# One routed tile after each graph's step from step 22 on, token sums inside later steps, values and turned adjacency kept in DRAM

**Profiler page.** One profiled execution on the slowest core, in us unless ns is written; L12 is line 12 of the kernel. 1 busy time (PEld: TensorE's weight loads), 2 busy tenths in 40 slices (PEclk: granted clock), 3 DMA queues, 4 the chain that ended last, 5 costly groups with the idle time before them and its releaser, 6 DMA issues.

```text
span 1226.5 us, 28146 instructions
## 1 busy us (share of the span) xinstructions
PE 1110.4 (91%) x7123; PEld 980.8 (80%) x7123; DVE 910.3 (74%) x2584; ACT 583.4 (48%) x1634; POOL 637.1 (52%) x968
## 2 busy tenths in 40 slices
PE   3899996999999999999999999998689999999910
PEld 2667774888888888888888888887689999999910
DVE  6687775888888888888888888887367777777512
ACT  2666562444444444444444444444457676767600
POOL 3453332444444555555656554443357677777555
PEclk8999997999999999999999999999699999999965
DMA  6344420000000111111111110002256667666545
GB/s 162 112 124 143 125 78 17 20 26 26 26 26 26 43 38 47 42 45 44 44 43 47 40 45 26 26 26 94 71 182 199 225 198 220 204 221 207 169 121 161
DMA packets 103172, 114.63 MB, mean 93 GB/s; under 512 B 13068, under 2 KB 94440, under 8 KB 103144
## 3 DMA queue, kind: packets, MB, share of 16 engines
q1 hardware_dynamic: 99304, 103.81, 27.3%
q0 software_dynamic: 3840, 10.49, 2.8%
HBM read 87.53 MB, written 26.74 MB: 93 GB/s over the span
## 4 chain that ended last, share of the span: by engine, by line
PE 78%; DVE 7%; issue 6%; POOL 4%; DMA 2%; ACT 2%; POOLq 0%; DVEq 0%; SPq 0%; ACTq 0%
PE bank L88 21%; PE bank L89 20%; PE bank L90 20%; PE bank L1422 7%; DVE wsplit L1239 2%; PE bank L1337 2%; PE bank L1439 2%; DVE wsplit L1231 1%; PE bank L1323 1%; PE bank L1366 1%; POOL fy L671 1%; PE bank L1377 1%; DMA fy<-routed_y,fslot 1%; POOL rstd L329 1%; DVE stats L316 1%
## 5 line engine op out<-in xcount | busy, mean ns | idle before, releaser
L560 POOL TENSOR_TENSOR aT_lo<-aT,aT_hi 128x256 fp32r<-128x256 f32 x128 | 94.9, 741 | 253.3 <-ACT aT L787 252.9
L88 PE MATMUL bank<-wsplit,xT_lo 128*128 128x512 f32 x512 | 209.4, 409 | 0.0
L89 PE MATMUL bank<-wsplit,xT_hi 128*128 128x512 f32 x512 | 203.6, 398 | 0.0
L90 PE MATMUL bank<-wsplit,xT_hi 128*128 128x512 f32 x512 | 202.4, 395 | 0.0
L642 POOL TENSOR_TENSOR h_lo<-hf,h_hi 128x512 fp32r<-128x512 f32 x92 | 162.2, 1793 | 31.9 <-ACT hf L872 31.9
L782 ACT CAST aT_hi<-bank 128x256 fp32r<-128x256 f32 x192 | 71.6, 373 | 224.2 <-PE bank L1422 224.0
L1146 DVE SCALAR_TENSOR_TENSOR even<-bank,gw,even 128x256 f32<-128x256 f32 x320 | 153.4, 479 | 9.8 <-PE bank L90 3.2
L326 POOL TENSOR_SCALAR veps<-mv 128x1 f32<-128x1 f32 x151 | 34.0, 225 | 161.8 <-DVE mv L320 154.5
L90 PEld LDWEIGHTS bank<-wsplit,xT_hi 128*128 128x128 f32 x512 | 96.8, 189 | 23.6
L88 PE MATMUL bank<-gnn_hi,aT_lo 128*128 128x256 f32 x384 | 111.4, 290 | 2.1 <-POOL aT_lo L560 2.1
L88 PE MATMUL bank<-wsplit,h_lo 128*128 128x256 f32 x368 | 106.1, 288 | 6.1 <-DVE wsplit L1239 5.7
(11 more groups left out here) (193 smaller groups left out, 3225.5 us busy)
## 6 DMA issues: line engine op xcount, KB each, us to landing
wraw<-in_L_ffn_w_dram SPq DMA_DIRECT2D x46, 1024.0 KB, 5.6
xa<-in_x_dram SPq DMA_DIRECT2D x64, 128.0 KB, 2.1
xin<-in_x_dram SPq DMA_DIRECT2D x64, 128.0 KB, 2.0
out_dram<-xo SPq DMA_DIRECT2D x64, 128.0 KB, 1.7
routed_x<-zeros SPq DMA_DIRECT2D x46, 128.0 KB, 1.8
mx<-routed_x SPq DMA_DIRECT2D x23, 256.0 KB, 2.7
routed_y<-my SPq DMA_DIRECT2D x23, 256.0 KB, 5.8
adjin<-in_adj_dram SPq DMA_DIRECT2D x64, 64.0 KB, 1.8
```

What stands on the lines that cost most here:

```text
L88: pe.matmul(out, lhs_lo, rhs_hi, start=first, stop=False)
L89: pe.matmul(out, lhs_hi, rhs_lo, start=False, stop=False)
L90: return pe.matmul(out, lhs_hi, rhs_hi, start=False, stop=last)
L560: nc.gpsimd.tensor_tensor(aT_lo[l][:, :], aT[l][:, :], aT_hi[l][:, :].bitcast(F32), ALU.subtract).then_inc(sem(f"aT{l}_split"), 1)
```

**Old kernel.**

| | us |
|---|---|
| median of 3 runs (lowest, highest) | 1229.06 (1227.39, 1231.11) |
| the profiled execution: its own time | 1228.15 |
| its span in the trace | 1226.5 |
| TensorE busy, matmuls | 1110.4 (91%) |
| VectorE, ScalarE, GpSimd busy | 910.3, 583.4, 637.1 |

**Reference program.**

```python
x = x + L0_gnn(layernorm(x), adj, nodemask, Wqk, Wv)       # w = q . (adj @ k) / 16; softmax(w) over nodes, times v
x = x + L0_ffn(layernorm(x), W_gate, b_gate, W_thr, ...)   # 8 dense experts, softmax gate less a threshold
x = x + L1_gnn(layernorm(x), adj, W1, b1, W2, b2, W3, b3)  # 3 layers: adj @ (h @ W) + b, relu after two
x = x + L1_ffn(layernorm(x), weights, indices, w1, w2)     # 8 routed experts of 256 -> 1024 -> 256, top 2

# L1_ffn, on the first T = 2048 tokens (16 graphs) as sorted by expert:
h = gelu(xg @ w1[e]);  y = h @ w2[e]
out = zeros((T, 256)).at[token_ids].add(weight * y)
```

**Change tried.** The 64 steps stay as they are in the order of their work, but from step 22 to step 43 every engine follows its part of step g with its part of a tile: TensorE does layer 1 of tile g-21 and layer 2 of the tile before. Tile 0's first layer follows step 21. The tiles have split weights of their own (`msplit`); PSUM banks are shared, and TensorE waits at each border between step and tile until the banks have been read. The scatter moves to steps 3 to 18 and takes its rows from SBUF. The sums of the 16 routed graphs are done in steps 47 to 62, one graph in each, with the gather one step ahead. The first stage stores values and turned adjacency in DRAM, and each step loads them again. The diff, cut to its core:

```diff
+    vd = nc.dram_tensor("values", [B, P, D], F32)
+    td = nc.dram_tensor("turned_adj", [B, P, P], F32)
...
-        m1h, m1l = (wsplit[:, i * HW:(i + 1) * HW].rearrange("p (k n) -> p k n", k=KD) for i in range(2))
+        m1h, m1l = (msplit[:, i * HW:(i + 1) * HW].rearrange("p (k n) -> p k n", k=KD) for i in range(2))
...
-        HIGH_FROM, LOW_FROM = 6, 8
+        HIGH_FROM, LOW_FROM = 8, 10
+        BEFORE = TT + 6
+        AFTER = BEFORE + TILES - 1
...
+        def tile_of(g):
+
+            return g.plus(1 - BEFORE)
+
+        def steps_with_tiles(eng, step):
+
+            for n in range(BEFORE, BEFORE + 2):
+                step(Graph(n, n // 2, n % 2))
+            pairs_of_graphs(eng, step, BEFORE + 2, AFTER - 2)
+            for n in range(AFTER - 2, AFTER):
                 step(Graph(n, n // 2, n % 2))
 
...
+            def stash(g):
+                sp.wait_ge(sem("adjT_kept"), g.n + 1)
+                sp.dma_start(td[bass.ds(g.n, 1)].rearrange("o p d -> (o p) d"), adjT_st[g.slot][:, :]).then_inc(
+                    sem(f"stashed{g.slot}"), 16)
+                sp.wait_ge(sem("v_kept"), g.n + 1)
+                sp.dma_start(vd[bass.ds(g.n, 1)].rearrange("o p d -> (o p) d"), v_st[g.slot][:, :]).then_inc(
+                    sem(f"stashed{g.slot}"), 16)
...
             def load2(g):
                 wait_from(sp, sem("x1_ready"), g.n - 1)
+                sp.dma_start(vin[g.par][:, :], vd[bass.ds(g.n, 1)].rearrange("o p d -> (o p) d")).then_inc(
+                    sem(f"x_in{g.par}"), 16)
                 sp.dma_start(xin[g.par][:, :], x[bass.ds(g.n, 1)].rearrange("o p d -> (o p) d")).then_inc(
                     sem(f"x_in{g.par}"), 16)
+
+            def load_adj(g):
+                wait_from(sp, sem("agg2_done"), g.n - 1)
+                sp.dma_start(adjTs[g.par][:, :], td[bass.ds(g.n, 1)].rearrange("o p d -> (o p) d")).then_inc(
+                    sem(f"adjT_in{g.par}"), 16)
 
...
+            def step_and_tile(g):
+                step(g)
+                j = tile_of(g)
+                if has_next(j, 1):
+                    load_w1(j.n + 1)
+                if has_next(j, 2):
+                    load_rows(j.n + 2)
+                load_w2(j.n)
+                store_tile(j.plus(-1))
+
...
+            def step_and_sum(g, load=True):
+                step(g, load)
+                t = g.n - COMBINE - 1
+                store_sum(t)
+                if not isinstance(t, int) or t + 1 < TT:
+                    load_x3(t + 1)
+
+            step_and_sum(Graph(COMBINE + 1, COMBINE // 2, 1))
+            pairs_of_graphs(sp, step_and_sum, COMBINE + 2, B - 4)
...
+            def scatter(g):
+
+                own_wait(pool, (sem("scattered"), g.n * (16 * TOP)))
+                nc.gpsimd.tensor_copy(sidx[:, :], slot_i[:, bass.ds(g.n * TOP, TOP)]).then_inc(sem("sidx_ready"), 1)
+                own_wait(pool, (sem("x3_ready"), g.n + 1), (sem("sidx_ready"), g.n + 1))
                 for k in range(TOP):
                     nc.gpsimd.indirect_dma_start(
                         out=xg[:, :], out_offset=bass.IndirectOffsetOnAxis(ap=sidx[:, k:k + 1], axis=0),
-                        in_=sx[:, :], in_offset=None).then_inc(sem("scattered"), 16)
-
...
+            def gather(t):
+
+                own_wait(pool, (sem("fy_in"), t.n * (16 * TOP)), (sem("f2"), t.n - 1))
+                nc.gpsimd.tensor_copy(fslot[:, :], slot_i[:, bass.ds(t.n * TOP, TOP)]).then_inc(sem("gidx_ready"), 1)
+                own_wait(pool, (sem("gidx_ready"), t.n + 1))
+                for k in range(TOP):
+                    nc.gpsimd.indirect_dma_start(
+                        out=fy[t.par][k][:, :], out_offset=None, in_=yg[:, :],
+                        in_offset=bass.IndirectOffsetOnAxis(ap=fslot[:, k:k + 1], axis=0)).then_inc(sem("fy_in"), 16)
...
+            def step_and_tile(g):
+                step(g)
+                j = tile_of(g)
+                if has_next(j, 2):
+                    rstd_rows(j.n + 2)
+                split_h(j)
...
+            def keep_y(g):
+                act.wait_ge(sem("layer2_done"), g.n + 1)
+                wait_from(act, sem(f"y_out{g.par}"), g.half * 16)
+                nc.scalar.copy(my[g.par][:, :], bank[1][:, :]).then_inc(sem("y_ready"), 1)
+
+            def step_and_tile(g):
+                step(g)
+                j = tile_of(g)
+                split_w2(j.n - 1)
+                gelu(j)
+                if has_next(j, 1):
+                    prepare(j.n + 1)
+                keep_y(j.plus(-1))
+
...
                 if nxt:
                     gate_end(new)
+                if summed:
+                    add_first(g.plus(-COMBINE - 1))
                 combine(g, 3)
+                if summed:
+                    add_second(g.plus(-COMBINE - 1))
...
+            def norm_rows(j):
+                rows_stats(j)
+                rows_apply(j)
+
+            def rows_stats(j):
+                dve.wait_ge(sem("rows_in"), (j + 1) * 16)
+                for h in range(HALVES):
+                    norm_stats(dve, mx[:, h * D:(h + 1) * D], LNM[h], f"m{h}", j)
...
+            def low_w2(j, last_tile=False):
+                for q in range(2):
+                    dve.wait_ge(sem("w2_hi"), j * 2 + (q + 1))
+                    lo = W2_AT[last_tile] + HW + q * HW // 2
+                    last = nc.vector.tensor_tensor(msplit[:, lo:lo + HW // 2],
+                                                   wraw[:, HW + q * HW // 2:HW + (q + 1) * HW // 2],
+                                                   msplit[:, lo - HW:lo - HW // 2].bitcast(F32), ALU.subtract)
+                last.then_inc(sem("w2_split"), 1)
+
+            def step_and_tile(g):
+                step(g)
+                j = tile_of(g)
+                if has_next(j, 2):
+                    rows_stats(j.n + 2)
+                low_w2(j.n - 1)
+                if has_next(j, 1):
+                    prepare(j.n + 1)
+                if has_next(j, 2):
+                    rows_apply(j.n + 2)
...
                     pe.wait_ge(sem("d_normed"), g.n + 1)
-                    pe.wait_ge(sem("adjTs_ready"), g.n + 1)
...
+                    experts(g, 0, 0)
                 turn_gw(g)
...
+            def banks_to_tile(n):
+
+                pe.wait_ge(sem("bias_kept"), n + 1)
+                pe.wait_ge(sem("gwT_split"), n + 1)
+                pe.wait_ge(sem("gneg_ready"), n + 2)
+                pe.wait_ge(sem("combined"), n * 9 + 2)
+
+            def banks_to_graph(j):
+
+                pe.wait_ge(sem("gelu"), (j + 1) * (KF // 2))
+                pe.wait_ge(sem("m_split"), min(j + 2, TILES) if isinstance(j, int) else j + 2)
+                wait_from(pe, sem("y_ready"), j)
+
+            def tile(g, j):
+                banks_to_tile(g.n)
+                layer1(j.n, [0, 1])
+                pe.wait_ge(sem("combined"), g.n * 9 + 8)
+                layer1(j.n, [2, 3])
+                if has_next(j, 1):
+                    turn_tile(j.n + 1)
+
+            def step_and_tile(g):
+                j = tile_of(g)
+                banks_to_graph(j.n - 1)
+                step(g, begin=True, ahead=False)
+                tile(g, j)
+                pe.wait_ge(sem("hid0_ready"), g.n)
+                layer2(j.plus(-1))
...
+            banks_to_graph(TILES - 1)
+            step(Graph(AFTER, AFTER // 2, AFTER % 2), begin=True)
+            pe.wait_ge(sem("hid0_ready"), AFTER)
+            layer2(Graph(TILES - 1, (TILES - 1) // 2, (TILES - 1) % 2))
+            pe.wait_ge(sem("y_ready"), TILES)
+            step(Graph(AFTER + 1, AFTER // 2, 1))
+            pairs_of_graphs(pe, step, COMBINE, B - 2)
+            step(Graph(B - 2, B // 2 - 1, 0))
...
```

More of the change, by code:

```diff
@@ L179, in build @@
         xa = [sb(f"xa{i}", [P, D], F32, phase1) for i in range(4)]
+        v_st = [sb(f"v_st{i}", [P, D], F32, phase1) for i in range(4)]
+        adjT_st = [sb(f"adjT_st{i}", [P, P], F32, phase1) for i in range(4)]
         phase1.close()
@@ L193, in build @@
         xin = [sb(f"xin{i}", [P, D]) for i in range(2)]
+        vin = [sb(f"vin{i}", [P, D]) for i in range(2)]
         stats = sb("stats", [P, 6])
@@ L201, in build @@
         rstdb = sb("rstdb", [P, 1])
+        statsm = [sb(f"statsm{i}", [P, 6]) for i in range(HALVES)]
+        mvm = [sb(f"mvm{i}", [P, 2]) for i in range(HALVES)]
+        vepsm = [sb(f"vepsm{i}", [P, 1]) for i in range(HALVES)]
+        rstdm = [sb(f"rstdm{i}", [P, 1]) for i in range(HALVES)]
         minus_half = sb("minus_half", [P, 1])
@@ L228, in build @@
         prow = sb("prow", [B, P])
[L230 to L233, removed]
         late = ExitStack()
+        msplit = sb("msplit", [P, 4 * KD * F], F32R, late)
         mx = sb("mx", [P, HALVES * D], F32, late)
@@ L242, in build @@
         my = [sb(f"my{i}", [P, HALVES * D], F32, late) for i in range(2)]
[L244 to L248, removed]
+        fx = sb("fx", [P, D], F32, late)
```

(188 more changed lines are left out.)

273 lines of the change are left out of this document (74 added, 199 removed).

**Outcome.** New time over old: 1.0561, so slower.

The kernel takes 1297.97 us (1296.27 to 1298.09) against 1228.22 us before: 5.6% slower, a ratio of 1.0561 with a 95% interval of 1.0539 to 1.0583. The span of the profiled execution is 1296.3 us.

A forecast was written before the change was run, and what follows sets the result against it. The prediction took TensorE to bound the kernel, with only its idle time removable: 1229 - 77 (idle) + 3 (sums) + 10 (last layers) + 3 (first loads) + 4 (stores) + 31 (tiles) = 1203 us, stated as 1205, range 1175 to 1235.

The forecast's parts named there:

- 3 for later first loads: At the end of stage one: the first loads of values wait for that end, 3 us.
- the term of 4 us: In stage one: its new stores of values and turned adjacency cost 4 us, an estimate.
- the forecast sum: Whole kernel: 1229 - 77 + 3 + 10 + 3 + 4 + 31 = 1203 us, stated as 1205.
- 77 us of idle time: TensorE idle time to go: 10.5 us between steps and tiles, 8.4 among tiles, 58.4 behind 1160 us.
- 10 for the last graph's layers: At the kernel's end: the last graph's layers drain without other work beside them, 10 us.
- 31 for the tiles: In the 22 steps with a tile: new waits cost 31 us in all against the tile stage's present waits.
- 1.4 us a tile: Steps with a tile: late layer 2 and the result's bank cost about 1.4 us each over the tile stage's present waits.
- The 5.8 us to landing: Steps with a tile: 256 KB of rows issued right after 1 MB of weights land 5.8 us later.
- the 8 us of waits among the tiles: In the tile stage before the change: 8.4 us of TensorE idle time, counted among the 77 us to go.
- 3 us for the sums: Later steps taking the token sums: VectorE has room for two more operations a step, so 3 us allowed.
- The strongest way to the other side: Steps with a tile: late rows and slow VectorE splits lose 5 us each, 110 us, about 1282 us; no chance given.

**Why the prediction was wrong.**

The change came out 5.6% slower, at 1297.97 us; 1205 us and a gain had been forecast.

**Main cause: a wait in SyncE's order in stage one.** The forecast took 7 us for stage one, 4 for its new stores and 3 for later first loads. It cost 46.6 us (the gate weights of the first graph, which mark the start of the steps, came at 244.4 us, 197.8 before), the largest part of the 70 us that the kernel lost. The loads were priced rightly: they took 2.5 us more. The stores were not: TensorE's last product for the values came at 228.2 us in place of 184.1, 44.1 us later. The stores went into SyncE's program between the loads, and each waits for ScalarE's copy of the values that TensorE has just made; every load behind it waits too, and the next values need those loads. SyncE spent 33.7 us in that wait. Shown by: with the two stores merged into one, nothing changed (1298.49 us, first gate weights at 248.6 us), since SyncE then waited 63.2 us; with that same store issued one graph later the first gate weights came at 204.7 us and the kernel took 1257.80 us, 40.7 us less. With the stores issued by ScalarE it took 1264.87 us. The rival, that 12.6 MB of stores slow the loads, accounts for little: in the run with the later store all of them were still moved, and the last product for the values came at 188.5 us, 4.4 us later than before the change. So the step that failed is the term of 4 us: it is about what the stores cost where nothing waits for them, and it leaves out the new wait and its way round the loop of load, compute, store and next load.

That term alone doesn't explain the sign. Without its 40 us the forecast sum would have been 1243 us, over the kernel before, but the other misses add up to 56 us, and with stage one mended alone the kernel still took 1257.80 us, 30 us more than before the change.

**Right in kind: TensorE's idle time behind the steps.** The forecast was that 77 us of idle time go. The stretch behind the last gate weights fell from 384.0 to 30.7 us, tiles and sums included, and the steps that took the tiles in rose by 345.2 us. Of the 77 us only 8 were left, where the forecast kept 36 (77 less 10 for the last graph's layers and 31 for the tiles). The 10 us were right: TensorE is idle for 10.5 of the last 30.3 us.

**Right in mechanism, low in size: the steps with a tile.** It was forecast that the rows land late behind a 1 MB load, that VectorE's statistics of them hold up the split of the second-layer weights, that layer 2 starts 1 to 2 us late and that the next step waits about 1 us for the tile's result, 1.4 us a tile over a step and a tile before. VectorE waited 19.8 us for the rows in 20 such steps, and TensorE 22.8 us ahead of layer 2 and 16.9 us for the result, so 1.0, 1.1 and 0.85 us each. A step with a tile took 25.0 us against about 23.0 (10.2 for a step before, and 12.8 for a tile: 280 us for the 21.8 tiles that 2184 matmuls at 100 a tile make): 2.0 us, 44 in all, not 31. With the split ahead of the statistics alone the kernel took 1269.80 us, 28 us less. Two faults of the working stand beside this. The 5.8 us to landing were read from the row of the results' stores (`routed_y`); the rows' loads (`mx`) took 2.7 us in that stretch before the change, and 4.9 after it. And the sum took off the 8 us of waits among the tiles with the 77, and then priced the new waits against those same waits, which counts them twice.

**Left out: the scatter steps; too low: the sum steps.** The forecast charged nothing for a scatter in every step and 3 us for the sums, by VectorE's room. These stretches cost 17.3 and 14.0 us, about 11.1 us a step against 10.2 to 10.3; 4 of the 17.3 lie in the steps that prepare the first tile. The cost comes by GpSimd: it copies the indices, idles 0.84 us, issues two indirect DMAs (1.11 and 0.96 us) and only then splits the aggregate, for which TensorE waited 9.1 us in 14 steps. Scatter and gather moved to the end of GpSimd's step gained nothing in all (1298.28 us; scatter steps 10.6, sum steps 12.0 us), so a simple matter of place it was not. With the copy of the indices at the start of the step, in a run with three further edits, the scatter steps took 10.3 to 10.4 us and the sum steps 10.7 to 11.0; with the later store or the earlier split alone both had stayed at 11.1. What keeps the sum steps 0.6 us over a step before was not isolated.

**The sum of the misses.** Stage one 40 us over its term, scatter steps 17, sum steps 11, tiles 28 (13 by the 2.0 us in place of 1.4, 8 counted twice, and 6 more outside the even steps, as in the first step with a tile, which took 26.9 us): 96 us, which is the distance from the forecast sum of 1203 us to the measured time within 1 us.

**The strongest way to the other side** had been put down to the steps with a tile, at 5 us each and 1282 us. The time went that way and further, but by other ways: those steps lost 2 us each, and stage one the most.

**Not the mixing itself.** With four waits mended (one later store a graph, the split ahead of the statistics, the wait for the tile's result at its first use, the index copy at the start) the kernel took 1200.29 us, 2.2% under the kernel before (interval 1.9 to 2.4%). That this is near the 1205 us forecast for the change as it stood is chance: its terms are others. Tiles and sums moved between the steps are a gain of 50 us in that run (247.3 and 384.0 us of before became 551.0 and 30.0), and stage one, the scatter steps and the sum steps take 20 of it back (6.1, 5.5 and 8.4).

**What to carry to other kernels.**

A store that waits for fresh results, put into the program that issues the loads, is a wait in the path of every later load: follow it round to what the next result needs, and place it where its data has long been ready. Here saving an issue didn't help while the wait stood (63.2 us of waiting in place of 33.7), and one graph of delay for the single store did (40.7 us). Price a move to another stage by the engine whose program has to take it in, with its idle gaps, and not by bytes or busy shares: GpSimd was busy for only 133 of 240 us in the stretch with the scatters, and they still held up the split behind them.

**What the runs showed of the hardware.**

- DMA issues of SyncE in direct succession stand 0.54 us apart, though the rows show 0.33 to 0.36 us for one.
- An indirect DMA of GpSimd whose indices had just been copied began 0.84 us after the copy; with the copy at the start of the step it began 0.16 us after the operation ahead of it.
- The gate's Exp and Tanh and the tiles' Gelu, now in turns, made ScalarE load its tables 46 times (two loads in the whole kernel before; groups of the changed kernel):

```profile
L893 ACT ACT_TABLE_LOAD x23 | 29.5, 1283 | 0.4
L796 ACT ACT_TABLE_LOAD x23 | 29.5, 1283 | 0.4
```

The Trainium skill (ScalarE: Activation LUTs, "What ACT_TABLE_LOAD costs") gives about 1283 ns for a load, and the trace agrees. These 59 us of ScalarE didn't end up on TensorE's path: in the run with four edits TensorE was busy in 522 of 530 us beside them.
